# First stage of a graph network: the nodes' projection on the weight column, from TensorE instead of VectorE

**Trace summary.** The page is one execution under the profiler, slowest core; times in us unless marked ns, Lnnn a source line. Parts: engine busy times, 40 slices in busy tenths (PEclk is TensorE's granted clock), DMA queues, the critical chain, the costliest instruction groups (busy, mean ns, idle before and its releaser), DMA issues. The chain is left out here.

```text
span 1805.1 us, 28891 instructions
## 1 busy us (share of the span) xinstructions
PE 1229.9 (68%) x8119; PEld 897.4 (50%) x8120; DVE 1274.6 (71%) x2909; ACT 335.9 (19%) x775; POOL 918.5 (51%) x914
## 2 busy tenths in 40 slices
PE   2574618888888299994444766666666646799990
PEld 0374614444443199884333333434334326799990
DVE  6987559999988667775646887666666675544444
ACT  1202200000000044441210111111111112244440
POOL 2000057777774056662048777777777710355540
PEclk9655559999998699997675998777777765799995
DMA  5061222111122034446369543344334426122227
GB/s 134 1 235 49 72 47 36 31 34 34 34 59 84 20 114 135 132 135 173 117 201 356 130 108 107 106 107 107 106 107 107 107 89 221 42 70 71 71 64 222
DMA packets 81807, 188.49 MB, mean 104 GB/s; under 512 B 20770, under 2 KB 38824, under 8 KB 81056
## 3 DMA queue, kind: packets, MB, share of 16 engines
q0 software_dynamic: 38960, 86.81, 18.7%
q1 hardware_dynamic: 42756, 100.68, 17.8%
HBM read 156.44 MB, written 31.39 MB: 104 GB/s over the span
## 5 line engine op out<-in xcount | busy, mean ns | idle before, releaser
L1685 POOL DMA_INDIRECT windows_ring<-z_table,tables_src_i x415 | 404.5, 975 | 175.1 <-issue 124.2
L1709 PE MATMUL windows_part<-windows_ring,windows_prob 128*125 128x257 f32 x830 | 316.8, 520 | 164.9 <-DVE windows_acc L1802 149.9
L1709 PEld LDWEIGHTS windows_part<-windows_ring,windows_prob 128*125 128x125 f32 x830 | 184.1, 249 | 297.3 <-issue 270.8
L914 POOL DMA_INDIRECT gat_edges_ring<-h_table,gat_edges_src_i x256 | 250.0, 977 | 88.0 <-issue 77.7
L956 PE MATMUL gat_edges_ps_sum<-gat_edges_payload,gat_edges_hi_hot 128*125 128x500 f32 x512 | 242.7, 631 | 58.8 <-DVE gat_edges_payload L1035 58.7
L1347 PEld LDWEIGHTS L_ffn_ps_h<-L_ffn_xs_t,L_ffn_w_now 128*128 128x128 f32 x1728 | 212.5, 196 | 17.7 <-issue 7.1
L1347 PE MATMUL L_ffn_ps_h<-L_ffn_xs_t,L_ffn_w_now 128*128 128x128 f32 x1728 | 217.4, 281 | 5.5 <-DVE L_ffn_xs_t L1417 3.6
L1308 POOL DMA_INDIRECT L_ffn_xs<-x_rows,L_ffn_from_i x108 | 122.0, 1129 | 184.7 <-DVE L_ffn_to_i L1160 152.4
L1357 PE MATMUL L_ffn_ps_y<-L_ffn_w_all,L_ffn_hidden_s 128*128 x864 | 204.3, 380 | 0.0
L1319 POOL DMA_INDIRECT y_rows<-L_ffn_y,L_ffn_to_i x108 | 126.3, 1169 | 148.4 <-DVE L_ffn_y L1429 148.4
L1802 DVE TENSOR_TENSOR windows_acc<-windows_part,windows_acc 125x257 f32 x415 | 176.8, 426 | 19.6 <-issue 3.7
(11 more groups left out here) (403 smaller groups left out, 1460.1 us busy)
## 6 DMA issues: line engine op xcount, KB each, us to landing
windows_dst_line<-dst_line_dram SPq DMA_DIRECT2D x24, 576.0 KB, 6.2
gcn_hi_line<-hi_line_dram SPq DMA_DIRECT2D x26, 512.0 KB, 4.4
L_ffn_attr<-in_edge_attr_dram SPq DMA_DIRECT2D x50, 250.0 KB
L_ffn_w_all<-in_L_ffn_W_dram SPq DMA_DIRECT2D x24, 512.0 KB
gat_edges_hi_line<-hi_line_dram SPq DMA_DIRECT2D x32, 250.0 KB
windows_ring<-z_table,tables_src_i POOLq DMA_INDIRECT x415, 2.8
L_ffn_y_back<-y_rows SPq DMA_DIRECT2D x10, 560.0 KB
gat_edges_ring<-h_table,gat_edges_src_i POOLq DMA_INDIRECT x256, 2.4
```

Of the source, the lines that this page charges most:

```text
L914: pool.indirect_dma_start(ring[:, slot, u, :], None, c.h_table, at).then_inc(gathered[slot], 16)
L1685: pool.indirect_dma_start(ring[:, s, u, :], None, c.z_table, at).then_inc(gathered[s], 16)
L1709: ins = pe.matmul(part[bank][:, 0:D + 1], prob[:, half, u, :], ring[:, s, u, 0:D + 1], start=True, stop=True)
```

**Old kernel.**

- time, median of 3 runs (lowest to highest): 1801.83 us (1800.67 to 1803.96)
- the profiled execution: its time / its span: 1806.92 us / 1805.1 us
- VectorE busy, whole span: 1274.6 us (71%)
- TensorE busy, whole span: 1229.9 us (68%)
- busy from 40 to 60 us: TensorE / VectorE / ScalarE: 18.74 / 20.00 / 14.18 us, granted clock 0.94
- busy from 60 to 80 us: TensorE / VectorE / ScalarE: 12.41 / 17.73 / 0.16 us, granted clock 0.50
- busy from 80 to 100 us: TensorE / VectorE / ScalarE: 6.45 / 17.08 / 1.89 us, granted clock 0.50
- ScalarE, the last 23 normalised columns: 14.72 us from 40.04 us on

**Task.**

```python
def _L0_gnn_ref(x, batch, edge_index, num_graphs, w1, b1, w2, b2, gcn_w, gcn_b):
    ...                                  # x arrives normalised (layernorm over 256)
    chn_mean = seg_sum / jnp.maximum(cnt, 1.0)[:, None]
    gate = jax.nn.sigmoid(jax.nn.relu(chn_mean @ w1 + b1) @ w2 + b2)
    chn_se = x * gate[batch]
    h = x @ gcn_w                        # (3125, 256) @ (256, 1)
    ...
    msg = h[src] * (dis[src] * dis[dst])[:, None]
    spa = jax.nn.sigmoid(jax.ops.segment_sum(msg, dst, num_segments=N) + gcn_b)
    return x * spa + x + chn_se
```

**Patch.** The 25 fused sums of VectorE go. TensorE transposes each normalised column (two transposes of 125x128 into two PSUM banks, up to four columns side by side). At the end of each group of four columns ScalarE copies the two banks to `now_t`, and TensorE multiplies each transposed column with the weight column: two accumulated products of one column per node column, into spare columns of the PSUM bank that holds the counts. VectorE copies the result to `h` right after it has copied the counts. The weight column is loaded as [128, 2] instead of as a row for every partition. The third line buffer of the lookup, which shares memory with `now`, may be filled as soon as `h` has been copied.

```diff
 (buffers)
-        gcn_w = m.sb("gcn_w", [P, D])
+        gcn_w = m.sb("gcn_w", [128, K])
-                prod = f.sb("prod", [P, 2, D])
                 now = f.sb("now", [P, 2, D])
+                now_t = f.sb("now_t", [128, K, 4 * P])
 (SyncE)
-                sp.dma_start(gcn_w[:], io["L0_gnn_gcn_w"].rearrange("d o -> o d").broadcast_to([P, D])).then_inc(gcn_in, 16)
+                for k in range(K):
+                    sp.dma_start(gcn_w[:, k:k + 1], io["L0_gnn_gcn_w"][k * 128:(k + 1) * 128, :]).then_inc(gcn_in, 16)
 (ScalarE, in the loop over the 25 columns)
                     act.activation(now[:, j % 2, :], c.x[:, j, :], ACT.Identity, bias=shift[:, j:j + 1],
                                    scale=small[:, 1, j:j + 1]).then_inc(now_ready, 1)
+                    if j + 1 in GROUP_ENDS:
+                        g = GROUP_ENDS.index(j + 1)
+                        act.wait_ge(now_turned, g + 1)
+                        for k in range(K):
+                            ins = act.copy(now_t[:, k, 0:(j % 4 + 1) * P], looked[2 + k][:, 0:(j % 4 + 1) * P])
+                        ins.then_inc(now_t_ready, 1)
 (TensorE)
+                def product_h(g):
+                    pe.wait_ge(now_t_ready, g + 1)
+                    for j in range(*NODE_GROUPS[g]):
+                        for k in range(K):
+                            pe.matmul(parts[0][0:P, IG + j:IG + j + 1], now_t[:, k, j % 4 * P:(j % 4 + 1) * P], gcn_w[:, k:k + 1],
+                                      start=(k == 0), stop=(k == K - 1))
+
                 for j in range(J):
                     pe.wait_ge(now_ready, j + 1)
-                    ins = pe.matmul(ps_gate[0:1, 0:D], c.ones[0:P, 0:1], now[:, j % 2, :], start=(j == 0), stop=(j == J - 1))
+                    pe.matmul(ps_gate[0:1, 0:D], c.ones[0:P, 0:1], now[:, j % 2, :], start=(j == 0), stop=(j == J - 1))
+                    if j % 4 == 0 and j:
+                        pe.wait_ge(now_t_ready, j // 4)
+                    for k in range(K):
+                        ins = pe.transpose(looked[2 + k][:, j % 4 * P:(j % 4 + 1) * P], now[:, j % 2, k * 128:(k + 1) * 128], c.ident[0:P, 0:P])
                     ins.then_inc(now_used, 1)
+                    if j + 1 in GROUP_ENDS:
+                        g = GROUP_ENDS.index(j + 1)
+                        pe.wait_ge(now_used, j + 1)
+                        pe.sem_inc(now_turned, 1)
+                        if g == 0:
+                            pe.wait_ge(gcn_in, 48)
+                            pe.wait_ge(hot_ready, 1)
+                        product_h(g)
 (VectorE)
                 v.tensor_copy(per_item[:, 0:IG], parts[0][:, 0:IG]).then_inc(per_item_ready, 1)
+                link(v.tensor_copy(h[:], parts[0][0:P, IG:IG + J]))
+                v.sem_inc(h_done, 1)
...
                 v.tensor_scalar(deg[:], node_sum[:], 1.0, None, ALU.add).then_inc(var_ready, 1)
-                v.wait_ge(gcn_in, 32)
-                for j in range(J):
-                    if j >= 2:
-                        v.wait_ge(chain, link.n + j - 1)
-                    v.scalar_tensor_tensor(prod[:, j % 2, :], c.x[:, j, :], small[:, 0, j:j + 1], gcn_w[:],
-                                           ALU.subtract, ALU.mult, accum_out=h[:, j:j + 1]).then_inc(chain, 1)
-                link.loop_end(J)
-                v.wait_ge(chain, link.n)
-                link(v.tensor_tensor(h[:], h[:], small[:, 1, :], ALU.mult))
-                v.sem_inc(h_done, 1)
+                v.wait_ge(gcn_in, 48)
                 compare(0)
```

More of the change, by code:

```diff
@@ L75 @@
 NODE_GROUPS = tuple((j, min(j + 4, J)) for j in range(0, J, 4))
+GROUP_ENDS = tuple(j1 for _, j1 in NODE_GROUPS)
 class Link:
@@ L346, in block_gcn @@
             m.sem(n) for n in ("hot_ready", "counted", "per_item_ready", "item_rows_turned", "item_rows_ready", "nodes_summed"))
+        now_turned, now_t_ready = m.sem("now_turned"), m.sem("now_t_ready")
         hot_t_ready, looked_up, looked_free = m.sem("hot_t_ready"), m.sem("looked_up"), m.sem("looked_free")
```

**Forecast.** VectorE was taken to set the pace, then to wait for TensorE's count: 41 us later, less 10 us saved, makes 31 us slower, since nothing else runs past the barrier behind the block. Forecast 1832 us, range 1816 to 1845 us.

**Outcome.** Slower: a run takes 1.4% more time than it did.

The kernel got slower: 1827.91 us (median of 4 runs, 1822.91 to 1833.42) against 1801.44 us for the kernel before (4 runs, 1800.67 to 1803.96). The ratio is 1.0145 with a 95% interval of 1.0111 to 1.018, or some 26 us.

The account below looks back on a forecast made before the run.

Parts of the forecast that it names:

- The path it named: TensorE's new work lands in front of the count VectorE needs: count near 111 us instead of 70 us, 41 us later.
- The saving, about 10 us: VectorE's path before the lookup: removing the 25 sums and scaling saves 10.5 us; new copy and root give back about 0.4.
- TensorE's sums over the nodes 16 us, and 5 us more at the lower clock: TensorE's 25 column sums before the count: 16 us, plus 5 us once the granted clock falls from 1.0 to 0.5.
- Its price of 0.64 us for a sum at the full clock: TensorE's column sums: a 256-wide float32 product takes 0.64 us, against 1.22 us at the lower clock.
- Transposes and products 27 us, from the router's loop in a later block: TensorE before the count: 50 transposes and 50 products cost 27 us, like the router's very similar 27.4 us.
- Halts 11 us: TensorE at group ends, waiting for ScalarE's two bank copies: about 1.6 us each, 11 us in seven groups.
- The sum of the loop, 59 us: TensorE's sums, lower clock, transposes, products and stalls: about 59 us from 39 us on, ending at 98 us.
- the forecast 11 to 15 us: TensorE's count after the loop, no longer overlapped: 416 times 27 to 36 ns, 11 to 15 us.
- TensorE's spare time of some 10 us in front of the count: TensorE's counting catches up with VectorE's pieces at about 65 us, then waits: only some 10 us to spare.
- The way to a faster kernel that the prediction named: TensorE keeps full clock and ScalarE's copies hide, count meets VectorE near 70 us: about 1792 us; chance of faster 0.04.

**Why the prediction was right.**

It forecast 1832 us, in a range of 1816 to 1845 us, slower with a chance of 0.93; 1827.91 us was measured. The path it named is the one that the runs show. Some of its terms were off, and in the sum their errors nearly cancel.

**The main cause.** The projection puts 39.6 us more into TensorE's queue in front of the edge count, and VectorE cannot go on without that count. TensorE's loop over the 25 columns grew from 16.4 us to 56.0 us, the count started at 96.2 us instead of running beside VectorE's own work, and VectorE waited 36.1 us for it where it had not waited before. Against that stand 10.4 us of VectorE's sums that are gone. What of the new work costs was found by taking parts out; each time is given against the kernel before, measured beside it. With VectorE's sums gone and the transposes alone added (no copies, no products, so no projection is computed) the loop took 23.0 us, VectorE waited 3.0 us, and the kernel took 1796.9 us, 7.3 us less than before. With ScalarE's copies and TensorE's halts added, but no products, the loop took 45.0 us, VectorE waited 25.2 us, and the kernel took 11.4 us more than before. With the products, issued one group later so that the halts were nearly gone, it was 49.0 us of loop, 29.1 us of waiting and 18.2 us more. With both, as in the change, 56.0 us, 36.1 us and 26.5 us more. So the end of each group makes the loss: handing four columns to ScalarE and back, and eight one-column products.

**The saving, about 10 us: right.** With VectorE's sums put back and TensorE's work kept, the kernel took 37.5 us more than the kernel before, and the sums held VectorE for the same 10.4 us as before. VectorE's timeline shows 37.3 us lost at the count and 27.1 us at the first lookup, so 10.2 us come back between them.

**TensorE's sums over the nodes 16 us, and 5 us more at the lower clock: right in size.** They took 21.8 us. But the prediction let the clock fall with time, as it had near 60 us before; in fact the work at each group's end brings it down. Its price of 0.64 us for a sum at the full clock was the pace at which ScalarE hands over columns (23 in 14.72 us); TensorE itself steps on from a sum in 0.52 us at the full clock and in 0.94 us at the lower one. At 1.0 a column's sum and two transposes step on in 0.88 us, at 0.5 in 1.55 us. With the transposes alone the clock stayed at 1.0 through the loop; with halts of 1.82 us and no products, or with products and hardly a halt, it fell to means between 0.5 and 0.83 in stretches of 10 us. In the change the sums lose 6.5 us by it (21.8 against 15.3 us) and the transposes 3.3 us (14.4 against 11.1 us).

The Trainium skill, page "TensorE: Matmul & The Clock Gate", section "A second HAM failure mode: psum-queue depth-cycling", tells of a bfloat16 kernel that cycles through PSUM banks, idles briefly and often between groups of matmuls, and whose clock goes up and down for it. The trace agrees: short regular halts, each under 2 us, with columns at both speeds between them. That a burst of one-column products does the same with pauses of only 0.15 us is shown only by the run with the products issued one group later.

**Transposes and products 27 us, from the router's loop in a later block: nearly right, in part by luck.** They took 14.4 + 15.2 = 29.6 us. The 27.4 us of the router run from its first product to its last, and leave out 16 of its 50 transposes, which start at 1484.0 and 1487.5 us; they took another 3.8 us. The router also ran at a granted clock of 0.50 throughout, and here the clock was higher for part of the loop. Eight products took 1.88 us at best, and up to 3.52 us in the run with the count taken into the loop, where the clock was 0.50.

**Halts 11 us: too high.** They came to 8.1 us. The two copies take 1.05 us together, and most of TensorE's halts 1.24 us each, where I had put 1.6 us.

**The sum of the loop, 59 us: 56.0 us.** The terms as measured add up to 59.5 us; 3.5 us of that is overlap of records that follow each other, which the prediction did not take off. The count took 11.2 us, at the low end of the forecast 11 to 15 us, and ended at 107.5 us instead of 111 us. That accounts for most of the 4 us by which the kernel came out under the forecast, which is also within the spread of its four runs.

**TensorE's spare time of some 10 us in front of the count: wrong, without weight in the sum.** With the transposes alone, the loop ended 7.2 us later than before (62.6 against 55.4 us), and VectorE already waited 3.0 us. So some 4 us were to spare: the count takes 11.1 us when all pieces are there, and has to begin by 59 us to end at 70 us.

**The way to a faster kernel that the prediction named (full clock, hidden copies, 1792 us): by an estimate, out of reach with these products.** No run had it. The loop with the transposes alone at a clock of 1.0 took 23.0 us; eight products at their best took 1.88 us, so 50 take some 11.8 us. With a count of 11.1 us the end would come near 86 us, and VectorE would wait some 15 us, more than the 10 us saved.

**Another order did not help.** With the count taken into the loop, and VectorE served at 86 us instead of 107.6 us, the first lookup began at 123.8 us instead of 123.6 us, and the kernel took 21.3 us more than before, with an interval that overlaps that of the change. What VectorE gained, TensorE lost: the clock was 0.50 from 50 to 100 us, and the same work took 9.0 us more. Whether this order would help at a higher clock is not shown.

What stays open: whether a form without one-column products, with the weight column held in the array and the transposed columns streamed past it, would keep the clock up and pay. That was not tried. Nor was it settled what share of the halts and of the products in the change itself brings the clock down, since each does it alone.

**What to carry to other kernels.**

Work moved from a busy engine to one that looks idle joins the queue in front of that engine's next result; ask who waits for that result and how much later it may come, here about 4 us, and not how busy the engine is over the span. Price a step that hands tiles to another engine and back at the clock that TensorE has with such breaks in it: in this loop they cost 10 us on the sums and transposes around them, beyond their own time. And when a kernel is taken apart, take out the parts by themselves and together: here the halts without products made the loop 22 us longer, the products with hardly a halt 26 us, and both together only 33 us.

**What was not expected of the hardware.**

- Halts of 1.82 us every four columns, in a loop that otherwise streams without a break, were enough for the granted clock to fall from 1.00 (40 to 45 us) to 0.50 (50 to 60 us). The same loop without them held 1.00 from 40 to 60 us.
- It fell as well where bursts of one-column products, 1.9 us and longer, stood in place of all halts but the first (0.66 between 60 and 70 us), and when the one-column count ran: in the run with the transposes alone the clock was 1.00 from 40 to 60 us, 0.76 from 60 to 70 us, where the count begins at 62.7 us, and 0.50 from 70 to 80 us.
- The first two columns of the loop took the slow pace (a first sum of 1.01 us at 40.24 us) although the granted clock of 40 to 45 us is shown as 1.00; the records do not say why.
- A one-column float32 product is far from free: eight of them, 16 records, took 1.88 us at best, some 118 ns a record, where the bfloat16 products of the count took 27 ns each (11.2 us for 416), and those at a granted clock of 0.50.
